# Transfers on ScalarE's queue, a fifth accumulator, bias additions and a down product placed earlier in a fused graph-and-attention layer

## The chip, the cores and the metric

The kernel runs on one core of a Trainium2 chip. The metric is device time in microseconds (us) for one execution of the whole program, as the median of several runs. Lower is better.

## What is computed

The layer takes 8192 nodes of 512 features and 131072 weighted edges, sorted by destination. Three branches share one normalized input. This is the reference, cut to its core:

```python
xn = _layernorm(x)
gnn = segment_sum(edge_weight[:, None] * (xn @ Wg.T)[src], dst, 8192)
# mix: attention with exponential features, linear in the number of nodes, then an MLP
h = layernorm(xn, g1, be1)
q, k, v = split(h @ Wqkv + bqkv)                      # 8 heads of 64
qp = exp(q @ Pmat - max) / 16 ; kp = exp(k @ Pmat - max) / 16      # 256 features
attn = (qp @ (kp.T @ v)) / (qp @ (sum(kp) + 1e-6))
y = xn + attn @ Wproj + bproj
mix = y + gelu(layernorm(y, g2, be2) @ W1 + b1) @ W2 + b2
x = x + gnn + mix
# last: a block with two lower triangular 512 x 512 matrices
x = x + gelu(_layernorm(x) @ tril(F1).T + fb1) @ tril(F2).T + fb2
```

## The kernel before

The 8192 rows are cut into 16 chunks of 512 rows (4 tiles of 128). The program has three phases. Phase A makes q, k, v, the projected rows `h_d` that the edges will gather, and sums kp.T v over all chunks. Phase B goes over the chunks again and finishes the attention and the MLP. Phase C is the triangular block. The change is in phase B. Its chunks 1 to 14 are one hardware loop; chunks 0 and 15 stand alone. Large products are made of three fp16 matmuls (high and low parts, `PARTS`), so a product over 512 inner elements takes 12 matmuls.

The edge sum runs through phase B as a filler. A **segment** is 256 edges: GpSimd gathers their rows from `h_d` into a ring of five, TensorE multiplies them with two one-hot tiles (`seg` in the tensor program, 6 matmuls at L1646), and VectorE adds the product to an accumulator (`seg_sum`, L1198) and makes the one-hot tiles of the segment two further on (`make_oh`, two instructions at L1187). TensorE thus waits at L1646 for L1187 of two segments ago. There are 40 segments in a chunk, and `SEG_FULL` says how many stand at each place that `SEG_AT` names; `fill(place)` issues them. Chunk 15 has 16.

Each engine has an order written out by hand. One pass of TensorE over a chunk is: eight `feature` products (L1722 and the turned maxima at L1727), four `att_product` (32 matmuls, L1736), four `att_turn` (L1744), the projection (L1792 and its last part L1798), transposes of the normalized rows (L1515), and eight `up` products (L1457). Between them stand the four `down` products of the chunk before (two halves of 12 matmuls at L1655, with a segment between the halves). VectorE takes each down product into a row tile (`take_down`, L1242); the rows 0 and 1 of it lie in `x1`, the rows 2 and 3 in `y23`. After the projection VectorE does `norm_rows`: it adds the product to the rows (L1219), makes the statistics and an inverse root by 9 small steps, and writes `shift` (L1230); VectorE then writes two of the normalized tiles and ScalarE two (L796). The transposes wait for all four. Banks of PSUM are used in the order of `b_orders`: a product takes the bank of the one four before it. So feature 3 can't start before the down product 0 has been taken, and before the change down product 2 needs the projected tile 0 to be taken.

SyncE's program has all transfers of phase B but one (the residual rows `in_x` into `z2`, L802, on ScalarE's queue). For every segment it waits until the sum is made, loads two numbers (L512, L513), and, where a block of 64 nodes ends, stores the accumulator to `agg_d` (L502); otherwise it waits until the stores so far have landed. Then it raises `acc_saved` (L520), for which `seg_sum` waits. With `AR` accumulators the sum of segment s waits for the save of segment s - AR + 1. Between these saves stand four transfers of the chunk, each behind its own wait: `store_y` (L486, waits for the down product 1 of the chunk before), `load_q` (L478), `load_xn` (L482) and `store_y3` (L490). The queue takes its instructions in order.

`add_b2` (L1249, L1250) adds the bias of the MLP to the rows of the chunk before ahead of `down_step(0)`. At L1314 the projection's bias is added to `xnb`.

Of the kernel before, what the change touches and what calls it, by code (L numbers as in the profile page):

```python
# [30 lines left out]
P = 128  # L31
# [8 lines left out]
NT = 4  # L40
# [21 lines left out]
AR = 4  # L62
# [10 lines left out]
assert GROUPS % GS == 0 and SEG % AR == 0 and SEG_LAST % AR == 0 and GT % SUP == 0  # L73
# [35 lines left out]
def b_orders(first=False, last=False):  # L109
# [3 lines left out]
    mm = feature(0, 1) + down(0) + feature(2, 3) + down(1) + feature(4) + [("a", 0)] + feature(5)  # L113
    mm += feature(6) + [("a", 1)] + feature(7) + [("a", 2), ("a", 3)] + some("proj") + down(2) + down(3)
# [18 lines left out]
SEG_AT = ("f1 d0 m0 f3 n0 d1 m1 f4 f5 n1 f6 f7 n2 n3 p0 p1 p2 p3 d2 d3 y h0 h1 h2 h3 u0 u1 u2 u3 u4 u5 u6 u7").split()  # L133
SEG_FULL = (1, 1, 1, 1, 2, 1, 1, 1, 1, 2, 1, 1, 2, 2) + (1,) * 7 + (0, 1, 1, 1) + (1, 2) * (JB // 2)
# [16 lines left out]
def build(nc, x, src, dst, ew, wgT, wqkv, bqkv, pmat, wproj, bproj, w1, b1, w2, b2, g1, be1, g2, be2,  # L151
# [15 lines left out]
    with ExitStack() as ctx:  # L167
# [6 lines left out]
        def layer(area, size):  # L174
# [140 lines left out]
            g_lo f2_full out_made qk_hi qk_lo v_made ga_hi ga_lo za_full za_hi za_lo g1_made pe_bias nm_made mt_full mt_made rows_made""".split()  # L315
# [8 lines left out]
         f1_full, g_tmp, g_hi, g_lo, f2_full, out_made, qk_hi, qk_lo, v_made, ga_hi, ga_lo, za_full, za_hi, za_lo, g1_made, pe_bias, nm_made, mt_full, mt_made, rows_made) = S.values()  # L324
# [73 lines left out]
        def _(sp):  # L398
# [81 lines left out]
            def load_xn(i):  # L480
                sp.wait_ge(x1_made, i * NT + NT)
                sp.dma_start(xnb, xn_v[:, (i + 1) % CHUNKS, :, :]).then_inc(xnb_loaded, 16)  # L482

            def store_y(i):
                sp.wait_ge(y_made, i * NT + 2)
                sp.dma_start(y_v[:, i, 0:2, :], x1[:, 0:2, :]).then_inc(y_stored, 16)  # L486
# [4 lines left out]
            load_q(0)  # L491
            load_xn(0)

# [11 lines left out]
            def flush(i, start, stop):  # L505
                if start == stop:
                    return
                with sp.Fori(start // AR, stop // AR) as r:
                    for a in range(AR):
                        s = (i - B1) * SEG + (r * AR + a)  # L510
                        hold(sp, acc_made, s + (ACC_CREDIT + 1))
                        up = sp.value_load(block_of[0:1, 0, bass.ds(s, 1)], min_val=0, max_val=2 * BLOCKS - 1)  # L512
                        down = sp.value_load(block_of[0:1, 1, bass.ds(s, 1)], min_val=0, max_val=2 * BLOCKS - 1)  # L513
                        for u, flagged in ((0, up), (1, down)):
                            with sp.If(flagged > BLOCKS - 1):
                                hold(sp, agg_stored[u], flagged * 16)
                                store_block(u, flagged, a)
                            with sp.If(flagged < BLOCKS):
                                hold(sp, agg_stored[u], flagged * 16 + AGG_CREDIT)
                        sp.sem_inc(acc_saved, 1)  # L520
# [1396 lines left out]
```

## Time and profile before

| | |
|---|---|
| median of 3 runs | 4009.29 us (4008.51 to 4022.38) |
| the profiled execution | 4012.4 us, span 4010.7 us |
| phase A, from the start | about 1590 us |
| phase B | about 1590 to 3740 us |
| phase C | about 3740 us to the end |
| TensorE busy | 3555.1 us (89%) |
| VectorE busy | 2433.4 us (61%) |
| ScalarE busy | 1208.6 us (30%) |
| GpSimd busy | 2158.7 us (54%) |
| mean granted TensorE clock | 0.936 of 2.4 GHz |

The busy time of TensorE includes the stretches at half clock, in which its matmuls take twice as long. The granted clock of a stretch is a mean over two levels, 1.0 (2.4 GHz) and 0.5 (1.2 GHz): a mean of 0.94 says that 12% of the time was at half clock. One pass of the loop of phase B (a "chunk" below) can be followed by the issue of `in_x` at L802, which comes once in each: 1782.5 us in chunk 1 and 3570.1 us in chunk 14, 13 passes later.

### The profile page before, as it was taken

What the parts mean: (1) busy time and instruction counts of PE and PEld (TensorE: products, weight loads), DVE (VectorE), ACT (ScalarE), POOL (GpSimd) and SP (SyncE); (2) the same over time, 40 slices, a digit from 0 to 9 for tenths busy, and PEclk for the clock granted to TensorE, in tenths of its full rate; (3) what the DMA queues carried; (4) which work ended last, traced back from release to release, by engine and by line L of the source; (5) the groups of instructions that cost most, each with busy time, mean ns of one, the idle gap of its engine ahead of it and who ended that gap; (6) DMA issues with size and microseconds to landing.
All of it is one profiled execution on the core that took longest, in us unless ns stands there. A gap on an engine that the chain in (4) does not pass through costs nothing.

```text
span 4010.7 us, 80213 instructions
## 1 busy us (share of the span) xinstructions
PE 3555.1 (89%) x20662; PEld 1820.4 (45%) x20662; DVE 2433.4 (61%) x5411; ACT 1208.6 (30%) x2194; POOL 2158.7 (54%) x2217
## 2 busy tenths in 40 slices
PE   6379998999999998899899998988988999989899
PEld 2235544554545554444444434443443444345455
DVE  5655555555555544466676666667666756675676
ACT  0233334333333332211221221122112212222676
POOL 1207777777777777555555555555555655552000
PEclk9689999999999998898899899899999989999999
DMA  2111111121111111366666566556666656664353
GB/s 82 58 64 55 55 55 45 45 66 45 55 55 44 55 45 44 106 207 179 185 199 207 176 184 203 182 179 213 197 190 187 212 187 188 190 211 158 137 202 137
DMA packets 244392, 529.78 MB, mean 132 GB/s; under 512 B 78421, under 2 KB 78549, under 8 KB 239513
## 3 DMA queue, kind: packets, MB, share of 16 engines
q0 software_dynamic: 124928, 303.70, 26.3%
q1 hardware_dynamic: 110616, 205.18, 14.4%
q10 hardware_dynamic: 8448, 16.78, 1.2%
q14 instruction: 296, 2.42, 0.2%
q8 instruction: 104, 1.70, 0.2%
HBM read 420.83 MB, written 104.66 MB: 131 GB/s over the span
## 4 chain that ended last, share of the span: by engine, by line
PE 47%; issue 18%; DVE 16%; SPq 8%; DMA 5%; ACT 4%; DVEq 2%; ACTq 0%
PE ps L1457 18%; PE ps L1558 6%; DMA agg_d<-arena 4%; PE ps L1736 4%; PE ps L1646 4%; PE ps L1655 3%; SPq L513 3%; PE ps L1869 3%; SPq L512 3%; DVE nmax L1265 2%; DVE arena L1187 1%; PE ps L1534 1%; DVE slots L1072 1%; DVE nmax L1129 1%; PE ps L1547 1%
## 5 line engine op out<-in xcount | busy, mean ns | idle before, releaser
L658 POOL DMA_INDIRECT arena<-h_d,slots x1152 | 1112.2, 965 | 869.4 <-PE ps L1646 561.8
L650 POOL DMA_INDIRECT slots_d<-edge x1024 | 1005.8, 982 | 467.7 <-issue 334.8
L1198 DVE SCALAR_TENSOR_TENSOR arena<-arena,keep,ps 128x512 f32<-128x512 f32 x576 | 429.0, 745 | 407.8 <-SPq L520 252.6
L1646 PE MATMUL ps<-arena 128*64 128x512 f16 x3456 | 500.3, 408 | 90.5 <-DVE arena L1187 90.0
L1457 PE MATMUL ps<-arena 128*128 128x512 f16 x1536 | 362.1, 390 | 30.4 <-ACT arena L743 28.9
L1457 PE MATMUL ps<-arena,w_s 128*128 128x512 f16 x1536 | 357.6, 384 | 23.8 <-DVE arena L1343 22.4
L1655 PE MATMUL ps<-w_s,arena 128*128 128x512 f16 x1536 | 355.3, 384 | 16.8 <-DVE arena L1219 15.2
L1187 DVE SCALAR_TENSOR_TENSOR arena<-lane_ids,slots 128x128 f16<-128x128 f32 x1156 | 352.3, 347 | 0.2 <-DVE slots L1359 0.2
L773 ACT ACTIVATE arena<-ps 128x512 f32<-128x512 f32 x256 | 138.7, 595 | 611.7 <-PE ps L1727 611.6
L1646 PEld LDWEIGHTS ps<-arena 128*64 128x64 f16 x3456 | 161.1, 113 | 336.6 <-DVE arena L1187 149.2
L1736 PEld LDWEIGHTS ps<-kv,arena 128*128 128x128 f32 x2048 | 293.1, 232 | 26.1 <-ACT arena L773 16.9
L1736 PE MATMUL ps<-kv,arena 128*128 128x65 f32 x2048 | 301.2, 317 | 0.0
L1558 PE MATMUL ps<-arena 128*128 128x65 f32 x2048 | 261.9, 290 | 11.7 <-DVE kv L1092 11.7
L1558 PEld LDWEIGHTS ps<-arena 128*128 128x128 f32 x2048 | 253.0, 205 | 24.9 <-issue 17.8
L1457 PEld LDWEIGHTS ps<-arena 128*128 128x128 f16 x1536 | 147.1, 101 | 224.8 <-ACT arena L743 38.7
L1457 PEld LDWEIGHTS ps<-arena,w_s 128*128 128x128 f16 x1536 | 141.8, 99 | 230.7 <-issue 46.3
L1655 PEld LDWEIGHTS ps<-w_s,arena 128*128 128x128 f16 x1536 | 143.6, 99 | 223.4 <-issue 40.9
L1072 DVE TENSOR_REDUCE slots<-ps 128x4 f32<-128x512 f32 x256 | 175.5, 686 | 103.9 <-PE ps L1547 99.1
L743 ACT ACTIVATE arena<-ps,nmax 128x256 f32<-128x256 f32 x512 | 196.6, 479 | 119.2 <-DVE nmax L1129 119.2
L1129 DVE TENSOR_REDUCE nmax<-ps 128x2 f32<-128x512 f32 x256 | 161.5, 683 | 108.5 <-PE ps L1534 108.5
L765 ACT ACTIVATE arena<-ps,b1c 128x512 f32<-128x512 f32 x128 | 87.9, 687 | 400.4 <-PE ps L1457 400.4
L1457 PE MATMUL ps<-arena,slots 128*128 128x512 f16 x768 | 180.3, 385 | 28.7 <-ACT arena L743 28.7
(235 smaller groups left out, 4530.0 us busy)
## 6 DMA issues: line engine op xcount, KB each, us to landing
arena<-h_d,slots POOLq DMA_INDIRECT x1152
arena<-qT_d SPq DMA_DIRECT2D x17, 1024.0 KB
arena<-xn_d SPq DMA_DIRECT2D x17, 1024.0 KB, 5.5
agg_d<-arena SPq DMA_DIRECT2D x129, 128.0 KB
arena<-in_x SPq DMA_DIRECT2D x16, 1024.0 KB
xn_d<-arena SPq DMA_DIRECT2D x16, 1024.0 KB, 4.3
qT_d<-arena SPq DMA_DIRECT2D x16, 1024.0 KB, 3.9
h_d<-arena SPq DMA_DIRECT2D x16, 1024.0 KB
```

What stands on the lines that cost most here:

```text
L650: pool.indirect_dma_start(out=slots_d, out_offset=bass.IndirectOffsetOnAxis(ap=addr[:, c:c + 1], axis=0), in_=rec[:, c, :], in_offset=None ...
L658: pool.indirect_dma_start(out=ring[:, gr % GS, t, :], out_offset=None, in_=h_d, in_offset=bass.IndirectOffsetOnAxis(ap=slots[:, gr * GT + ...
L743: ins = a.activation(kp[:, h % 2, t, e * NF:(e + 1) * NF], mm_bank(MM_A["e", m])[:, e * NF:(e + 1) * NF], ACT.Exp, bias=nmax[:, m, e:e + 1])
L1072: vec.tensor_reduce(pos[:, r * SORT_COLS:(r + 1) * SORT_COLS], ps[:, RANK_BANK, :].rearrange("p (b c) -> p c b", c=SORT_COLS), X, ALU.max)\
L1129: vec.tensor_reduce(nmax[:, m, :], mm_bank(MM_A["e", m]).rearrange("p (e f) -> p e f", e=2), X, ALU.max, negate=True).then_inc(max_made, 1)
L1187: last = vec.scalar_tensor_tensor(oh[:, b * SUP + t, :, :], lane_ids[:, :].unsqueeze(1).broadcast_to([P, 2, LANES]), slots[:, bass.ds(c, 1 ...
L1198: vec.scalar_tensor_tensor(acc[:, k % AR, :], acc[:, (k - 1) % AR, :], keep[:, bass.ds(s, 1)], ps[:, SEG0 + k % 2, :], ALU.mult, ALU.add). ...
L1457: ins = mm(bank, lhs[p], rhs[q], start=start and c == 0, stop=c == n - 1)
L1558: ins = mm(ps[:, KV_BANK, r * VW:(r + 1) * VW], kp[:, h % 2, t // 2 * 2 + e, f:f + P], v[:, t, 2 * h + e, :], start=t == 0, stop=t == NT - 1)
L1646: ins = mm(ps[u * LANES:(u + 1) * LANES, SEG0 + k % 2, :], oh[:, k % 2 * SUP + u, p, :], ring[:, gr % GS, k % GSUP * SUP + u, q * D:(q + 1 ...
L1655: ins = mm(bank, gT[:, p, j, t * P:(t + 1) * P], w2_s[:, q, j, :], start=j == 0 and c == 0, stop=j == JB - 1 and c == len(PARTS) - 1)
L1736: ins = mm(att_out[:, t // 2, t % 2 * 2 + e, :], qpT[h % 2][:, 2 * f + e, t * P:(t + 1) * P], kv[:, 2 * h + e, f, :], start=f == 0, stop=f ...
```

## The change

The four transfers of a chunk leave SyncE's program. ScalarE now issues them: the store of rows 0 and 1 and the load of q behind its last feature exponential, the load of `xnb` behind the normalized tiles, and the store of rows 2 and 3 behind the copies of the transposes, ahead of `in_x`. SyncE has only the saves, in one inner loop of five instead of five loops of four. `AR` goes from 4 to 5. `add_b2` becomes two: `add_b2_late` (rows 2 and 3) ahead of `down_step(1)`, and `add_b2_taken` (rows 0 and 1) behind the product has been taken, with a semaphore of its own, `yb_made`, for the store. The addition to `xnb` moves ahead of the first division. `down_step(2)`, with its segment, moves from behind the projection to between the attention products 1 and 2.

```diff
-AR = 4
+AR = 5
-    mm = feature(0, 1) + down(0) + feature(2, 3) + down(1) + feature(4) + [("a", 0)] + feature(5)
-    mm += feature(6) + [("a", 1)] + feature(7) + [("a", 2), ("a", 3)] + some("proj") + down(2) + down(3)
+    mm = feature(0, 1) + down(0) + feature(2, 3) + down(1) + feature(4) + [("a", 0)] + feature(5) + down(2)
+    mm += feature(6) + [("a", 1)] + feature(7) + [("a", 2), ("a", 3)] + some("proj") + down(3)
...
-            def load_q(i):
-                sp.wait_ge(exp_made, (i + 1) * MS + CHUNKS * MS)
-                sp.dma_start(qTb.rearrange("p h k n -> p (h k n)"), qT_v[:, (i + 1) % CHUNKS, :]).then_inc(qb_loaded, 16)
...
-            def b_chunk(i, count):
-
-                f1, f2, f3, f4 = (seg_before(count, p) // AR * AR for p in ("m1", "f7", "d2", "y"))
-                flush(i, 0, f1)
-                store_y(i - 1)
-                flush(i, f1, f2)
-                load_q(i)
-                flush(i, f2, f3)
-                load_xn(i)
-                flush(i, f3, f4)
-                store_y3(i - 1)
-                flush(i, f4, count)
-            with sp.Fori(B1, CHUNKS - 1) as i:
-                b_chunk(i, SEG)
-            b_chunk(CHUNKS - 1, SEG_LAST)
+            with sp.Fori(B1, CHUNKS - 1) as i:
+                with sp.Fori(0, SEG // AR) as r:
+                    for a in range(AR):
+                        flush_at(i, r, a)
...
                     if u in (9, 13):
                         att_high(i, (u - 9) // 4)
+                if not first:
+                    hold(act, yb_made, i)
+                    act.dma_start(y_v[:, i - 1, 0:2, :], x1[:, 0:2, :]).then_inc(y_stored, 16)
+                if not last:
+                    hold(act, exp_made, i * MS + (CHUNKS * MS + MS))
+                    act.dma_start(qTb.rearrange("p h k n -> p (h k n)"), qT_v[:, i + 1, :]).then_inc(qb_loaded, 16)
                 att_high(i, 2)
...
+                if not last:
+                    hold(act, x1_made, i * NT + NT)
+                    act.dma_start(xnb, xn_v[:, i + 1, :, :]).then_inc(xnb_loaded, 16)
                 for k in range(KB):
                     act.wait_ge(tr_full, i * KB + (k + 1))
                     a.activation(h2T[:, 0, k, :], ps[:, TR0 + k % 2, :], ACT.Copy).then_inc(hi_made, 1)
+                if not first:
+                    hold(act, y_made, i * NT)
+                    act.dma_start(y_v[:, i - 1, 2:NT, :], y23).then_inc(y3_stored, 16)
                 act.dma_start(z2, x_v[:, i, :, :]).then_inc(xres_loaded, 16)
...
-            def add_b2(i):
+            def add_b2_late(i):
 
                 hold(dve, y0_made, i * NT + NT)
-                row = brow[:, 1, :].unsqueeze(1).broadcast_to([P, 2, D])
-                vec.tensor_tensor(x1[:, 0:2, :], x1[:, 0:2, :], row, ALU.add)
-                link(vec.tensor_tensor(y23, y23, row, ALU.add))
+                link(vec.tensor_tensor(y23, y23, b2_rows, ALU.add))
+
+            def add_b2_taken(i):
+
+                hold(dve, y_made, i * NT + 2)
+                vec.tensor_tensor(x1[:, 0:2, :], x1[:, 0:2, :], b2_rows, ALU.add).then_inc(yb_made, 1)
```

The new order shows at three places. The first is VectorE at the start of a chunk in the loop, before and after. L1198 is the sum of a segment, L1187 its one-hot tiles, L1249 and L1250 the two additions of `add_b2`, L1242 the taking of the down product 0. In the changed kernel these lines are 1190, 1179, 1242 (and 1247) and 1234.

```order
667 L341 ISA
668 L1249 TENSOR_TENSOR arena<-arena,brow 128x1024
669 L1250 TENSOR_TENSOR arena<-arena,brow 128x1024
...
673 L1198 SCALAR_TENSOR_TENSOR arena<-arena,keep,ps 128x512
...
675 L1187 SCALAR_TENSOR_TENSOR arena<-lane_ids,slots 128x128
...
677 L1187 SCALAR_TENSOR_TENSOR arena<-lane_ids,slots 128x128
...
680 L1242 SCALAR_TENSOR_TENSOR arena<-ps,arena 128x512
```

```order
666 L1179 SCALAR_TENSOR_TENSOR arena<-lane_ids,slots 128x128
...
669 L1190 SCALAR_TENSOR_TENSOR arena<-arena,keep,ps 128x512
...
671 L1179 SCALAR_TENSOR_TENSOR arena<-lane_ids,slots 128x128
...
673 L1179 SCALAR_TENSOR_TENSOR arena<-lane_ids,slots 128x128
...
676 L1234 SCALAR_TENSOR_TENSOR arena<-ps,arena 128x512
```

The two additions no longer stand between the first segment and the product's taking; only a segment does.

The second is TensorE in the same loop, behind the attention product 1 and its two segments. L1655 is half a down product, L1646 a segment, L1722 the feature product 6.

```order
 L1646 MATMUL ps<-arena 64x512 x6
+L1713 REGISTER_ALU
+L1655 MATMUL ps<-w_s,arena 128x512 x12
+L1642 REGISTER_ALU
+L1646 MATMUL ps<-arena 64x512 x6
+L1655 MATMUL ps<-w_s,arena 128x512 x12
 L1713 REGISTER_ALU x2
 L1722 MATMUL ps<-arena,pbd 128x512 x6
```

The down product 2, with the segment between its halves, has come here; behind the projection one such product is left.

The third is ScalarE's program of the changed kernel from the last feature exponential (L753) to the Gelu's table. L757 copies an attention tile, L782 writes the two normalized tiles, L790 copies the transposes.

```order
322 L753 ACTIVATE arena<-ps 128x512
323 L774 ISA
324 L774 DMA y_d<-arena 128x2x512
325 L341 ISA
326 L777 ISA
327 L777 DMA arena<-qT_d 128x4096
...
332 L782 ACTIVATE arena<-arena,shift,rstd 128x512 x2
...
335 L787 DMA arena<-xn_d 128x4x512
...
338 L790 ACTIVATE arena<-ps 128x512 x2
...
340 L793 DMA y_d<-arena 128x2x512
...
342 L794 DMA arena<-in_x 128x4x512
```

Before, only the last of these five transfers stood in ScalarE's program; now it also follows a store of 512 KB that is issued just ahead of it.

## Rows read from the trace of the kernel before

**Rows 1.** The page: the profiled execution.

```profile
span 4010.7 us, 80213 instructions
```

**Rows 2.** Stretches: start and end, length, busy time per engine, granted clock, DMA share, GB/s.

```profile
1782.50:3570.10 1787.60, 1614.27 (x9416) 775.36 (x9414) 1181.52 (x2627) 366.70 (x625) 1002.04 (x1041) 0.94 0.63 193
2194.20:2332.60 138.40, 126.90 (x728) 62.33 (x726) 91.04 (x203) 28.22 (x49) 77.04 (x81) 0.91 0.63 191
2890.50:3023.80 133.30, 118.08 (x728) 55.03 (x726) 90.65 (x203) 28.24 (x49) 76.79 (x81) 0.99 0.65 198
2381.00:2400.00 19.00, 15.72 (x77) 9.56 (x77) 9.95 (x20) 2.17 (x4) 6.62 (x7) 0.66 0.34 95
2454.00:2470.00 16.00, 13.61 (x71) 5.42 (x69) 12.79 (x39) 1.52 (x2) 4.74 (x5) 1.00 0.48 147
```

**Rows 3.** Waits over 13 chunks, 1782.5 to 3570.1: total us, times, longest.

```profile
DVE arena L1198 <- SPq L520: 239.0, 146, 5.3
...
DVE rden L1289 <- PE ps L1736: 96.3, 37, 5.4
PE ps L1646 <- DVE arena L1187: 84.6, 88, 3.2
...
PE ps L1722 <- DVE arena L1242: 37.7, 13, 3.8
...
PE ps L1457 <- DVE arena L1343: 18.0, 13, 1.4
...
PE ps L1655 <- DVE arena L1219: 15.2, 9, 2.6
...
PE ps L1515 <- DVE arena L1343: 7.9, 13, 0.6
```

**Rows 4.** The same view of one chunk's up products, 2334 to 2374.

```profile
PE ps L1646 <- DVE arena L1187: 2.4, 4, 0.7
```

**Rows 5.** SyncE's own waits over the same 13 chunks.

```profile
SPq L486 <- DVE arena L1242: 134.8, 13, 13.6
SPq L342 <- DMA agg_d<-arena: 65.5, 57, 5.7
```

**Rows 6.** The chain of waits: SyncE's first load for two segments running.

```profile
2295.84 0.27 SPq L512
...
2298.27 0.27 SPq L512
```

**Rows 7.** Timeline at a chunk's start: start, us, engine, line, what [idle before, releaser].

```profile
2378.28 0.75 DVE L1198 SCALAR_TENSOR_TENSOR arena<-arena,keep,ps 128x512 f32<-128x512 f32 x1 [3.64 <-SPq L520]
...
2381.14 1.23 DVE L1249 TENSOR_TENSOR arena<-arena,brow 128x1024 f32<-128x1024 f32 x1 [1.59 <-issue]
...
2384.22 0.75 DVE L1198 SCALAR_TENSOR_TENSOR arena<-arena,keep,ps 128x512 f32<-128x512 f32 x1 [0.72 <-DVE arena L1250]
...
2385.41 0.69 DVE L1242 SCALAR_TENSOR_TENSOR arena<-ps,arena 128x512 f32<-128x512 f32 x1
...
2386.15 0.82 PE L1722 MATMUL ps<-arena,pbd 64*128 64x512 f16 x6 [3.28 <-DVE arena L1242]
```

**Rows 8.** Timeline: the addition to `xnb`.

```profile
2273.51 2.29 DVE L1314 TENSOR_TENSOR arena<-arena,brow 128x2048 f32<-128x2048 f32 x1
```

**Rows 9.** Timeline from the projection's last part to the first up product.

```profile
2311.07 2.76 PE L1798 MATMUL ps<-wproj_s,arena 128*128 128x512 f16 x12
2314.93 2.76 PE L1655 MATMUL ps<-w_s,arena 128*128 128x512 f16 x12 [1.10 <-DVE arena L1219]
...
2334.54 2.76 PE L1457 MATMUL ps<-arena,w_s 128*128 128x512 f16 x12 [1.38 <-DVE arena L1343]
...
2314.19 1.28 DVE L1219 SCALAR_TENSOR_TENSOR arena<-ps,arena 128x512 f32<-128x512 f32 x2
...
2323.75 1.52 ACT L796 ACTIVATE arena<-arena,shift,rstd 128x512 f32<-128x512 f32 x2 [23.14 <-DVE shift L1230]
```

**Rows 10.** The tile `in_x`: from issue to landing, over all its transfers.

```profile
DMA to landing us min/median/max: 5.3/11.0/13.7
```

More of the change, by code:

```diff
@@ L72 @@
 PBD_CLEARED, EARLY_CONSTS, ALL_CONSTS = 1, 14, 22
-assert GROUPS % GS == 0 and SEG % AR == 0 and SEG_LAST % AR == 0 and GT % SUP == 0
+assert GROUPS % GS == 0 and SEG % AR == 0 and GT % SUP == 0
 OWN, RANK_UNIT = 32768.0, 8.0
@@ L473, in _ @@
             sp.dma_start(xnb, xn_v[:, 0, :, :]).then_inc(xnb_loaded, 16)
-            def load_q(i):
-                sp.wait_ge(exp_made, (i + 1) * MS + CHUNKS * MS)
-                sp.dma_start(qTb.rearrange("p h k n -> p (h k n)"), qT_v[:, (i + 1) % CHUNKS, :]).then_inc(qb_loaded, 16)
-            def load_xn(i):
-                sp.wait_ge(x1_made, i * NT + NT)
-                sp.dma_start(xnb, xn_v[:, (i + 1) % CHUNKS, :, :]).then_inc(xnb_loaded, 16)
             def store_y(i):
-                sp.wait_ge(y_made, i * NT + 2)
+                sp.wait_ge(yb_made, i + 1)
                 sp.dma_start(y_v[:, i, 0:2, :], x1[:, 0:2, :]).then_inc(y_stored, 16)
@@ L503, in store_block @@
                     .then_inc(agg_stored[u], 16)
[L505 to L508, printed above, removed]
-                    for a in range(AR):
[L510 to L520, printed above, removed]
@@ L536, in _, with flush_at @@
-            b_chunk(CHUNKS - 1, SEG_LAST)
+            def flush_at(i, r, a):
+                s = (i - B1) * SEG + (r * AR + a)
+                hold(sp, acc_made, s + (ACC_CREDIT + 1))
+                up = sp.value_load(block_of[0:1, 0, bass.ds(s, 1)], min_val=0, max_val=2 * BLOCKS - 1)
+                down = sp.value_load(block_of[0:1, 1, bass.ds(s, 1)], min_val=0, max_val=2 * BLOCKS - 1)
+                for u, flagged in ((0, up), (1, down)):
+                    with sp.If(flagged > BLOCKS - 1):
+                        hold(sp, agg_stored[u], flagged * 16)
+                        store_block(u, flagged, a)
+                    with sp.If(flagged < BLOCKS):
+                        hold(sp, agg_stored[u], flagged * 16 + AGG_CREDIT)
+                sp.sem_inc(acc_saved, 1)
@@ L538, in y_load @@
+            with sp.Fori(B1, CHUNKS - 1) as i:
+                with sp.Fori(0, SEG // AR) as r:
+                    for a in range(AR):
+                        flush_at(i, r, a)
+            with sp.Fori(0, SEG_LAST // AR) as r:
+                for a in range(AR):
+                    flush_at(CHUNKS - 1, r, a)
+            for a in range(SEG_LAST % AR):
+                flush_at(CHUNKS - 1, SEG_LAST // AR, a)
             def y_load(c):
@@ L550, in out_store @@
                 sp.dma_start(out_v[:, c, :, :], x2b[:, c % YR, :, :]).then_inc(out_stored[c % YR], 16)
[L552 to L553 removed]
+            sp.wait_ge(qb_loaded, 16 * CHUNKS)
+            sp.wait_ge(xnb_loaded, 16 * CHUNKS)
             sp.wait_ge(z2_made, CHUNKS * NT)
@@ L1303, in b_chunk @@
                 fill("f1")
-                if not first:
-                    add_b2(i - 1)
                 down_step(0)
@@ L1315, in b_chunk @@
                     .then_inc(xb_made, 1)
+                divide(0)
+                fill("n0")
+                if not first:
+                    add_b2_late(i - 1)
+                down_step(1)
+                fill("m1")
                 fill("f4")
                 att_low(0)
+                if not first:
+                    add_b2_taken(i - 1)
                 fill("f5")
@@ L1320, in b_chunk @@
                 fill("n1")
+                down_step(2)
                 fill("f6")
@@ L1414, in _ @@
             low(flat(f1_s[:, 1]), flat(f1_raw), flat(f1_s[:, 0]), ffn_low)
-            add_b2(last)
+            add_b2_late(last)
             take_down(last, 0)
@@ L1420, in _ @@
             take_down(last, 1)
+            add_b2_taken(last)
             root(0)
@@ L1773, in b_chunk @@
                 fill("n1")
+                down_step(2)
                 feature(6)
```

19 lines of the change are left out of this document (5 added, 14 removed).

## The prediction, made before the changed kernel ran

> **What bounds the kernel now.** I read the stretches first. The change lies in phase B, whose loop has 14 passes; 13 of them are in the first of [rows 2]: 1787.6 us, 137.5 us a chunk, with TensorE busy for 1614.3 us. So TensorE works 124.2 us of a chunk and is idle for 13.3 us. Nothing else is near that share: VectorE 1181.5 us, GpSimd 1002.0 us, ScalarE 366.7 us. TensorE is the engine to follow, and what it can gain is of two kinds: idle time, and the time that it spends at half clock.
>
> The granted clock of the 13 chunks is 0.94, which is 0.06 x 2 x 137.5 = 16.5 us a chunk at half clock. What a microsecond at half clock costs, two chunks with the same 728 matmuls tell [rows 2]. One is busy for 126.90 us at 0.91 (24.9 us at half clock), the other for 118.08 us at 0.99 (2.7 us). The difference is 8.8 us for 22.2 us, or 0.40 us each: less than half, since some work there isn't bound by the array. So 16.5 us at half clock cost 6.6 us a chunk.
>
> The idle time comes from the waits [rows 3], divided by 13 chunks. TensorE waits 6.5 us for one-hot tiles (L1187), 2.9 us for the down product 0 to be taken (L1242), 1.2 us ahead of the down product 2 (L1219), 0.6 us between the transposes and 1.4 us ahead of the first up product (L1343): 12.6 us; 0.7 us are smaller waits. Of the 6.5 us, 2.4 us are four short waits among the up products [rows 4], which the change doesn't touch. The other 4.1 us have a cause further back: VectorE waits 239.0 us for SyncE's saves (18.4 us a chunk) [rows 3]. SyncE in turn stands for 134.8 us, 10.4 us a chunk, in front of the store of y, which waits for the down product 1 [rows 5]. Behind it in the queue are the saves. SyncE is slow besides: a save without a store takes 2.43 us [rows 6], 97 us for 40, and the landings of the stores hold it for another 5.0 us a chunk [rows 5].
>
> **The change part by part.** All is per chunk.
>
> *Additions ahead of down product 0.* The chunk's first segment on VectorE starts at 2378.28, the additions at 2381.14, the next segment at 2384.22, the taking at 2385.41 to 2386.10; TensorE resumes at 2386.15 after 3.28 us [rows 7]. From 2381.14 on, 3.1 us go away. The hole of 1.59 us ahead of the additions has no releaser, and I leave it in place for the segment that now stands there. The taking ends at 3.0 us earlier, 2383.0, and TensorE began to wait at 2382.9. Bounds for the wait that remains: nothing, or the whole 1.6 us once more. I take 0.6 us, so 2.9 becomes 0.6.
>
> *The two new places of the additions, and the one to `xnb`.* 1.2 us each [rows 7] and 2.3 us [rows 8], all on VectorE. The first and the third stand around the first division, where VectorE waits for attention products (96.3 us over the 13 chunks, 7.4 us a chunk [rows 3]); the other stands behind an attention tile. Cost nothing: 4.7 us are covered by 7.4. If that cover is gone they reach TensorE through the one-hot tiles, 4.7 us at the most.
>
> *SyncE's queue and the fifth accumulator.* The 10.4 us in front of the store go away, and a sum may now be one segment further ahead. From the chunk's start to the projection's end there are 23 segments, in about 62 us of TensorE's work without the stalls, 2.7 us each; a save is 2.43 us, with its share of the landings 2.43 + 5.0/40 = 2.6 us. SyncE keeps pace there, but only just. Bounds: all of the 4.1 us go, or half of them stay. I take all of it, since the stall itself is behind the store, and SyncE will have one segment of slack more.
>
> *Transfers on ScalarE.* Five issues instead of one, well under 1 us each by my estimate. ScalarE is busy for 28 of 137 us [rows 2]; the pair behind the last exponential comes before a wait for TensorE, the others too. Cost nothing. But `in_x` is now behind a 512 KB store in the same queue. It lands a median 11.0 us after its issue, at the most 13.7 [rows 10], and VectorE wants it some 12.4 us after (in the passes on time, an estimate from the distance of L802 to its reader). The issue comes about 0.5 us later. Bounds: no wait, or the store's half of the bytes first, 5.5 us later, a wait of 4.6 us. Both transfers were in flight together before as well, so I take the lower side: 0.7 us.
>
> *Down product 2 moved.* This is the part that costs. From the projection's last part at 2311.07 to the first up product at 2334.54 are 23.5 us, with idle of 1.10, 0.6 and 1.38 us [rows 9, 3]: 20.4 us of work. The product taken out, with its segment, is twice 2.7 us and 0.8 us [rows 9]: 6.2 us. So 14.2 us remain to cover the same chain: the normalization takes from 2314.19 to the end of the second tile at 2325.27, 11.1 us [rows 9], and the first up product comes 9.3 us behind it. In that 9.3 us VectorE has one segment (1.2 us) and one taking (0.6 us) less [rows 7], so 7.5 us. Where does the normalization start? In this chunk 3.1 us behind the projection's last part, since VectorE was late; it can't be below 0.9 us; with the last segment done on time I take 1.7 us. The up product then comes at 1.7 + 11.1 + 7.5 = 20.3 us. Idle there: 20.3 - 14.2 = 6.1 us, where it was 3.2 us. In one piece it is the wait for the normalized tiles: ready at 12.8 us, TensorE done with the projection, one product and two segments at 2.7 + 6.2 + 0.8 = 9.7 us, so 3.1 us at L1515, and the rest between the transposes.
>
> *Half clock.* The falls of the clock follow stalls: around the stall of 3.28 us the granted clock is 0.66 over 19 us [rows 2, 7], 12.9 us at half. But a stretch with 2.4 us idle behind a projection has 1.00 [rows 2]. The two stalls of 2 to 4 us at the chunk's start and behind down product 1 go, and the new one of 3.1 us comes. Bounds: 0 and 12.9 us. I take 9 us, nearer the row whose stall is as long. 16.5 becomes 9: 7.5 x 0.40 = 3.0 us gained.
>
> *Sum.* Idle after: 0.6 + 2.4 + 6.1 + 0.7 (small) + 0.7 (`in_x`) = 10.5 us, 2.8 us less than 13.3. With the clock 5.8 us; times 14 chunks 81 us. Chunks 0 and 15 have the new stall without most of the gains, and I put them at nothing together. The profiled execution took 4012.4 us, for a span of 4010.7 [rows 1], and lies 3 us over the median, within the runs shown; I don't correct for that. 4012.4 - 81 = 3931 us.
>
> **The rivals.**
> - *The clock stays up behind the new stall,* as the row with 1.00 says [rows 2]. Then 2.8 + 6.6 = 9.4 us a chunk, 3881 us. Against: 3.1 us is longer than 2.4, and short waits follow it. 0.17.
> - *SyncE stays behind.* Half of the 4.1 us stays (2.0), and the normalization starts as late as in [rows 9] (1.4): 3.4 us more a chunk, 3979 us. For: 2.6 against 2.7 us. Against: a fifth accumulator. 0.10.
> - *Two falls of the clock* in a chunk, 24 us at half: 15 x 0.40 = 6 us more, 4015 us, no change. For: idle of 6.1 us in 20 us of work, in three pieces. The Trainium skill, "TensorE: Matmul & The Clock Gate", section "A second HAM failure mode: psum-queue depth-cycling", tells of a kernel whose frequent small gaps between groups of matmuls made the clock swing; it would speak for this case. 0.10.
> - *`in_x` lands late: slower.* VectorE stands at the first residual addition, and TensorE behind it at the one-hot tiles. 4.6 us instead of 0.7, and a fall of the clock of 12.9 us for it (5.2 us): 9.1 us more a chunk, 127 us, 4058 us. It decides from a wait of about 2.5 us on, a landing at 14.4 us. For: the maximum of 13.7 us [rows 10] without anything ahead. Against: the bytes in flight are the same. 0.08.
> - *The move of the transfers gives nothing.* If what holds VectorE back isn't the store's wait but something that goes with the bytes, the 4.1 us and the late start (1.4) stay, and the half clock stays at 16.5 us: 10.5 + 5.5 - 13.3 = 2.7 us more than before, 4050 us, slower. Against: 10.4 us in front of L486 [rows 5] is a wait for VectorE, not for a transfer. The Trainium skill, "DMA: Bandwidth & Descriptors", section "Issuing engines are not separate DMA queues", says that transfers from all issuing engines share the same 16 DMA engines, and that spreading them saves only sequencer time; by it alone this is the case. 0.04.
>
> **How the numbers follow.** Forecast 0.45 (its own range 3905 to 3960), the rivals 0.49 as given, 0.06 for others, half of them faster. About 0.5%, or 20 us, is what can be told from no change. Faster: 0.45 + 0.17 + 0.10 + 0.03 = 0.75. Same: 0.10 and 0.03 for others: 0.13. Slower: 0.08 + 0.04 = 0.12. The range from 3870 to 4020 us holds the forecast and the first three rivals, 0.82.
>
> **What the profile would show.** Right: the wait L1722 for the taking falls from 2.9 to under 1 us; VectorE's wait for SyncE falls from 18 to under 5 us a chunk; a wait of about 3 us at the first transposes in each chunk; a granted clock of 0.96 or 0.97 in the loop; a period near 131.7 us. Wrong: a clock of 0.99 and more, or of 0.92; a wait for `in_x` of over 2.5 us; a wait for SyncE over 10 us a chunk.

## The result

The changed kernel takes 3870.66 us (median of 4 runs, 3859.94 to 3881.66), against 4008.9 us before (median of 4, 3994.82 to 4022.38). The ratio is 0.9656, with a 95% interval of 0.9611 to 0.9701: 138 us faster. The forecast was 81 us faster and 3931 us; the measured time lies at the lower edge of the range, 3870 to 4020 us. The profiled execution took 3859.94 us, the fastest of the four; it lies 152 us under the profiled execution before (4012.4 us), and that difference, not the 138 us between the medians, is what the rows below account for.

First the page of the changed kernel, its span and the granted clock in 40 slices of time. The digits for phase B begin at about the seventeenth slice.

```profile
span 3858.2 us, 80139 instructions
...
...
PEclk9689999999999999799999999999999999999999
```

The clock is 9 in all slices of phase B but its first. Next the stretches, which answer to [rows 2]: 13 passes of the loop (between issues of `in_x`, now at L794), and 19 us around the new stall.

```profile
1774.60:3415.80 1641.20, 1536.37 (x9412) 728.72 (x9412) 1182.55 (x2628) 367.64 (x624) 1023.38 (x1041) 0.98 0.70 209
2393.00:2412.00 19.00, 14.22 (x72) 6.37 (x71) 13.03 (x36) 6.45 (x9) 9.15 (x11) 0.82 0.74 229
```

A chunk takes 126.2 us, where it took 137.5. TensorE is busy for 118.2 us of it (124.2 before) and idle for 8.1 us (13.3 before). At a mean clock of 0.98 it is at half clock for about 5 us (16.5 before); added up from the trace without rounding, it is 5.8 us (17.1 before). So the 11.3 us come from both accounts in like parts: 5.3 us of idle time and 6.0 us of faster matmuls. Over the 13 passes they are 146 of the 152 us. VectorE's work, 91 us a chunk, is what it was.

Now the waits over these 13 chunks, to be held against [rows 3]. L1190 is the sum of a segment (L1198 before), L1179 its one-hot tiles, L1234 the taking of a down product, L782 ScalarE's normalized tiles, L1342 the low parts, L506 SyncE's save.

```profile
DVE rden L1286 <- PE ps L1736: 67.2, 39, 2.1
PE ps L1515 <- ACT arena L782: 48.7, 13, 3.8
DVE arena L1190 <- SPq L506: 44.5, 37, 3.9
PE ps L1646 <- DVE arena L1179: 33.6, 52, 1.7
PE ps L1457 <- DVE arena L1342: 12.3, 12, 1.2
...
DVE arena L1257 <- DMA arena<-in_x: 3.5, 5, 1.2
PE ps L1722 <- DVE arena L1234: 3.4, 7, 1.0
PE ps L1515 <- DVE arena L1342: 1.8, 4, 0.5
```

The wait for down product 0 has gone from 37.7 to 3.4 us, the one for one-hot tiles from 84.6 to 33.6 us, and VectorE's wait for SyncE from 239.0 to 44.5 us. A new row stands second: TensorE waits at the first transposes for ScalarE's normalized tiles, 13 times in 13 chunks, 3.7 us each. SyncE's own waits, which answer to [rows 5], show why the saves are on time: nothing of the chunk's other work is left in its queue.

```profile
SPq L342 <- DVE arena L1190: 139.0, 73, 8.1
SPq L342 <- DMA agg_d<-arena: 80.8, 73, 5.2
```

SyncE now waits mostly for the sums that it is to save. Before, it stood for 134.8 us in front of a store.

The start of a chunk, as in [rows 7]: VectorE's first segments, the taking, and what stands before the first division (L1305 is the addition to `xnb`).

```profile
2327.05 0.75 DVE L1190 SCALAR_TENSOR_TENSOR arena<-arena,keep,ps 128x512 f32<-128x512 f32 x1 [1.78 <-issue]
...
2328.24 0.68 DVE L1234 SCALAR_TENSOR_TENSOR arena<-ps,arena 128x512 f32<-128x512 f32 x1
...
2331.54 0.75 DVE L1190 SCALAR_TENSOR_TENSOR arena<-arena,keep,ps 128x512 f32<-128x512 f32 x1 [1.44 <-SPq L506]
...
2332.73 2.28 DVE L1305 TENSOR_TENSOR arena<-arena,brow 128x2048 f32<-128x2048 f32 x1
2334.93 0.20 DVE L1286 RECIPROCAL rden<-ps 128x8 f32<-128x8 f32 x1
```

The hole without a releaser has stayed, 1.78 us ahead of the second segment. The taking starts at 2328.24 and TensorE's feature product 3 at 2329.07, without a wait:

```profile
2328.00 0.82 PE L1722 MATMUL ps<-arena,pbd 64*128 64x512 f16 x6
2328.75 0.39 PE L1727 MATMUL ps<-arena 32*128 32x512 f16 x2
2329.07 0.82 PE L1722 MATMUL ps<-arena,pbd 64*128 64x512 f16 x6
```

And the stretch behind the projection, TensorE first, then ScalarE (as [rows 9]).

```profile
2385.22 2.76 PE L1799 MATMUL ps<-wproj_s,arena 128*128 128x512 f16 x12
...
2391.28 2.76 PE L1655 MATMUL ps<-w_s,arena 128*128 128x512 f16 x12
2393.97 0.84 PE L1646 MATMUL ps<-arena 128*64 128x512 f16 x6
2398.55 1.97 PE L1515 MATMUL ps<-ident,arena 128*128 128x128 f32 x8 [3.74 <-ACT arena L782]
2400.45 1.49 PE L1646 MATMUL ps<-arena 128*64 128x512 f16 x6
...
2406.79 1.47 PE L1457 MATMUL ps<-arena,w_s 128*128 128x512 f16 x6 [1.04 <-DVE arena L1342]
```

```profile
2397.70 0.80 ACT L782 ACTIVATE arena<-arena,shift,rstd 128x512 f32<-128x512 f32 x1
...
2405.22 0.40 ACTq L793 DMA_DIRECT2D y_d<-arena  x1
2405.78 0.38 ACTq L794 DMA_DIRECT2D arena<-in_x  x1
```

TensorE is done with one down product and two segments at 2394.8 and stands until the last normalized tile at 2398.5. Behind the stall six segment matmuls take 1.49 us instead of 0.84: this is the half clock, one fall in each chunk, where there were mostly two. Short stretches say where it lies:

```profile
2393.00:2396.00 3.00, 1.81 (x11) 0.55 (x9) 1.56 (x10) 0.00 (x0) 1.43 (x3) 1.00 0.52 139
2396.00:2398.00 2.00, 0.00 (x0) 0.00 (x0) 1.47 (x5) 1.02 (x2) 1.60 (x2) 0.86 0.40 115
2402.00:2404.00 2.00, 2.00 (x10) 0.94 (x10) 1.51 (x4) 0.60 (x1) 0.94 (x1) 0.50 0.56 214
2406.00:2408.00 2.00, 1.21 (x6) 0.60 (x7) 1.92 (x5) 1.28 (x1) 1.39 (x3) 1.00 0.80 285
```

The clock falls inside the stall, at about 2397.4, and is back at about 2404.2: 6.8 us, of which 1.1 us pass while TensorE stands. Over the 13 chunks the fall lasts 6.8 us nine times and 3.4 us four times.

### The profile page after: what moved, and what is told of

It reads as the page before. It is cut to its first block, busy times and chain, and to the rows that moved or that the text cites. A ratio compares the mean times of both kernels' runs of the same rounds, so it can differ in the third digit from the quotient of the medians.

```text
span 3858.2 us, 80139 instructions
## 1 busy us (share of the span) xinstructions
PE 3466.7 (90%) x20662; PEld 1766.6 (46%) x20662; DVE 2433.6 (63%) x5411; ACT 1209.6 (31%) x2194; POOL 2179.2 (56%) x2217
## 4 chain that ended last, share of the span: by engine, by line
PE 62%; DVE 15%; issue 12%; ACT 4%; DMA 3%; DVEq 2%; SPq 1%; ACTq 0%
PE ps L1457 19%; PE ps L1646 8%; PE ps L1558 7%; PE ps L1736 6%; PE ps L1655 5%; PE ps L1793 3%; PE ps L1869 3%; DVE nmax L1262 2%; PE ps L1722 2%; DMA arena<-in_x 2%; PE ps L1534 1%; DVE nmax L1121 1%; DVE slots L1064 1%; DVE arena L1179 1%; PE ps L1547 1%
## 5 line engine op out<-in xcount | busy, mean ns | idle before, releaser
L638 POOL DMA_INDIRECT arena<-h_d,slots x1152 | 1135.3, 985 | 700.1 <-PE ps L1646 397.5
L1190 DVE SCALAR_TENSOR_TENSOR arena<-arena,keep,ps 128x512 f32<-128x512 f32 x576 | 427.8, 743 | 268.9 <-PE ps L1646 176.5
L1646 PE MATMUL ps<-arena 128*64 128x512 f16 x3456 | 480.5, 396 | 36.9 <-DVE arena L1179 36.9
L1655 PE MATMUL ps<-w_s,arena 128*128 128x512 f16 x1536 | 352.2, 380 | 1.2 <-DVE arena L1342 1.2
L1179 DVE SCALAR_TENSOR_TENSOR arena<-lane_ids,slots 128x128 f16<-128x128 f32 x1156 | 350.6, 344 | 0.2 <-DVE slots L1358 0.2
L753 ACT ACTIVATE arena<-ps 128x512 f32<-128x512 f32 x256 | 138.6, 595 | 532.2 <-PE ps L1727 524.5
L1646 PEld LDWEIGHTS ps<-arena 128*64 128x64 f16 x3456 | 158.3, 111 | 268.7 <-DVE arena L1179 97.3
L1736 PEld LDWEIGHTS ps<-kv,arena 128*128 128x128 f32 x2048 | 236.8, 194 | 19.2 <-ACT arena L753 18.7
L1736 PE MATMUL ps<-kv,arena 128*128 128x65 f32 x2048 | 243.9, 278 | 0.0
L1655 PEld LDWEIGHTS ps<-w_s,arena 128*128 128x128 f16 x1536 | 141.6, 98 | 201.5 <-issue 37.0
## 6 DMA issues: line engine op xcount, KB each, us to landing
arena<-in_x ACTq DMA_DIRECT2D x16, 1024.0 KB, 10.7
```

Of the source, the lines that this page charges most:

```text
L638: pool.indirect_dma_start(out=ring[:, gr % GS, t, :], out_offset=None, in_=h_d, in_offset=bass.IndirectOffsetOnAxis(ap=slots[:, gr * GT + ...
L1179: last = vec.scalar_tensor_tensor(oh[:, b * SUP + t, :, :], lane_ids[:, :].unsqueeze(1).broadcast_to([P, 2, LANES]), slots[:, bass.ds(c, 1 ...
L1190: vec.scalar_tensor_tensor(acc[:, k % AR, :], acc[:, (k - 1) % AR, :], keep[:, bass.ds(s, 1)], ps[:, SEG0 + k % 2, :], ALU.mult, ALU.add). ...
L1646: ins = mm(ps[u * LANES:(u + 1) * LANES, SEG0 + k % 2, :], oh[:, k % 2 * SUP + u, p, :], ring[:, gr % GS, k % GSUP * SUP + u, q * D:(q + 1 ...
L1655: ins = mm(bank, gT[:, p, j, t * P:(t + 1) * P], w2_s[:, q, j, :], start=j == 0 and c == 0, stop=j == JB - 1 and c == len(PARTS) - 1)
L1736: ins = mm(att_out[:, t // 2, t % 2 * 2 + e, :], qpT[h % 2][:, 2 * f + e, t * P:(t + 1) * P], kv[:, 2 * h + e, f, :], start=f == 0, stop=f ...
```

## Experiments

All eleven ran beside runs of the kernel before. The times, and the account of one chunk from each profile over the same 13 passes (idle time and half-clock time added up from the trace):

| kernel | median us | ratio to before, 95% | period | idle | at half clock |
|---|---|---|---|---|---|
| before | 4008.9 | | 137.5 | 13.3 | 17.1 |
| changed | 3870.66 | 0.9656 (0.9611 to 0.9701) | 126.2 | 8.1 | 5.8 |
| down product 2 back | 3800.75 | 0.9494 (0.9432 to 0.9556) | 122.6 | 6.4 | 0.3 |
| four accumulators | 3860.32 | 0.9642 (0.9579 to 0.9705) | 126.3 | 8.4 | 5.2 |
| additions back | 3950.07 | 0.9885 (0.9815 to 0.9954) | 132.7 | 10.4 | 14.9 |
| transfers back on SyncE | 4057.01 | 1.0129 (1.0062 to 1.0196) | 139.9 | 17.5 | 16.8 |
| transfers on ScalarE alone | 3901.22 | 0.9727 (0.9688 to 0.9766) | 130.2 | 9.2 | 10.8 |
| down product 2 moved alone | 4055.02 | 1.0111 (1.0073 to 1.0150) | 140.5 | 14.3 | 22.3 |
| down back, segments first | 3792.26 | 0.9452 (0.9413 to 0.9492) | 121.5 | 5.1 | 0.5 |
| down back, four accumulators | 3823.07 | 0.9536 (0.9489 to 0.9582) | 123.9 | 7.2 | 1.3 |
| changed, once more | 3865.27 | 0.9646 (0.9611 to 0.9680) | | | |
| `in_x` ahead of the store | 3863.34 | 0.9647 (0.9612 to 0.9681) | | | |
| addition to `xnb` back | 3862.27 | 0.9656 (0.9616 to 0.9695) | | | |

**The down product 2 back behind the projection.**

```diff
                 fill("n1")
-                down_step(2)
                 fill("f6")
...
                 norm_rows(i)
+                down_step(2)
                 down_step(3)
```

> The changed kernel with the down product 2 back behind the projection; all else as changed. Theory (the move costs time, the rest of the change gains it): in the changed kernel TensorE waits 3.75 us a chunk at the first transposes and runs some 6 us a chunk at half clock behind it. Both go; the waits ahead of the transposes and the up products return to 0.6 and 1.4 us. Idle 7.9 -> about 5.5 us, half clock -> near 0, period 126.2 -> about 121.5 us, total about 3860 - 65 = 3795 us for the profiled run (ratio to before about 0.945). Rival (the move gives SyncE's saves the time they need): 22 segments then fall in 56 us, 2.5 us each against 2.6 us for a save; VectorE's wait for SyncE grows from 3.6 us a chunk to 10 or more, TensorE waits at L1646 again, and the period stays at 126 us or goes above.

Measured: 3800.75 us, 70 us faster than the changed kernel. The stretch of 13 passes and its waits:

```profile
1771.70:3365.00 1593.30, 1510.08 (x9412) 716.28 (x9412) 1177.40 (x2629) 366.97 (x625) 1023.67 (x1041) 1.00 0.70 216
```

```profile
DVE arena L1190 <- SPq L506: 50.8, 50, 3.5
PE ps L1646 <- DVE arena L1179: 36.2, 52, 2.8
...
PE ps L1646 <- DMA arena<-h_d,slots: 9.6, 11, 1.6
```

The wait for the normalized tiles is gone from the list and the clock is 1.00. VectorE's wait for SyncE rises from 44.5 to 50.8 us only: the rival, that the move gives the saves their time, falls. What is new is small: 9.6 us of TensorE's waits are for gathered rows. Idle time falls by 1.7 us a chunk and the busy time, with the clock, by 2.0 us. So the moved product was a loss inside a gain.

**Four accumulators.** The edit is `AR = 4`, nothing else.

> The changed kernel with four accumulators instead of five. Theory (what held VectorE back was the store of y in front of the saves, not the number of accumulators): VectorE waits for SyncE some 2 to 4 us a chunk more than the 3.6 us of the changed kernel, and little of it reaches TensorE: period 126.2 -> 126 to 127.5 us, total +0 to +18 us. Rival (the fifth accumulator carries the gain): 4 us a chunk return at L1646 with a fall of the clock, period 131 us or more, total +70 us.

Measured: 3860.32 us, within the noise of the changed kernel. VectorE waits 63.9 us for SyncE over 13 chunks instead of 44.5, and TensorE's wait at L1646 is 33.3 us, as before the edit.

```profile
DVE arena L1190 <- SPq L506: 63.9, 46, 3.6
...
PE ps L1646 <- DVE arena L1179: 33.3, 52, 1.8
```

The fifth accumulator does nothing in the changed kernel.

**Both bias additions back ahead of down product 0.**

```diff
                 fill("f1")
+                if not first:
+                    add_b2_late(i - 1)
                 down_step(0)
...
                 att_low(0)
-                if not first:
-                    add_b2_taken(i - 1)
```

Here `add_b2_late` adds to all four tiles, and the store waits for `y_made` again.

> The changed kernel with both bias additions of the MLP back in one place ahead of down product 0; the transfers stay on ScalarE. Theory: the wait for the taking of down product 0 returns from 0.3 to about 2.9 us a chunk, and with it a fall of the clock of 3 to 14 us at half clock (mean 9): 2.6 + 3.6 = 6.2 us a chunk, period about 132.5 us, total about +87 us (3945 us). Rival (the wait was only as long as it was because SyncE was late at a chunk's start): the wait returns to under 1 us, period 126 to 127 us, total +0 to +15 us.

Measured: 3950.07 us, 79 us slower than the changed kernel. The wait of TensorE for the taking, here L1720, is back at 3.0 us a chunk, and the clock with it (the same 13 passes, granted clock 0.94):

```profile
PE ps L1513 <- ACT arena L782: 44.1, 13, 3.4
PE ps L1720 <- DVE arena L1234: 39.1, 13, 3.6
```

```profile
1773.80:3498.90 1725.10, 1590.07 (x9412) 756.93 (x9412) 1187.83 (x2629) 367.49 (x624) 1022.24 (x1041) 0.94 0.66 199
```

Of the 6.5 us a chunk only 2.3 us are idle time; 9 us more at half clock make up the rest. The rival, that SyncE's lateness had made this wait, falls.

**The transfers back in SyncE's queue.**

```diff
-            with sp.Fori(B1, CHUNKS - 1) as i:
-                with sp.Fori(0, SEG // AR) as r:
...
+                f1, f2, f3, f4 = (seg_before(count, p) // AR * AR for p in ("m1", "f7", "d3", "y"))
+                flush(i, 0, f1)
+                store_y(i - 1)
+                flush(i, f1, f2)
+                load_q(i)
+                flush(i, f2, f3)
+                load_xn(i)
+                flush(i, f3, f4)
+                store_y3(i - 1)
+                flush(i, f4, count)
```

> The changed kernel with the four transfers of a chunk back in SyncE's queue, at the places they had among the saves; five accumulators, the additions and the down product as changed. Theory (the queue is the cause of the stall behind down product 1): SyncE stands some 10 us or more a chunk in front of the store of y, VectorE's wait for it rises from 3.6 to 12 us or more a chunk, a stall of 1 to 3 us returns behind down product 1 with a fall of the clock: 3 to 8 us a chunk, total +40 to +110 us. Rival (the fifth accumulator alone is enough cover): VectorE waits more, TensorE does not; period within 1 us of 126.2, total within 15 us.

Measured: 4057.01 us, 186 us slower than the changed kernel and slower than the one before: more than expected. SyncE's waits, and those of VectorE and TensorE, over 13 chunks (L490 is the store of rows 2 and 3, L486 that of rows 0 and 1, L1527 the transposes, L1354 the low parts):

```profile
SPq L490 <- DVE arena L1246: 106.9, 13, 8.3
SPq L486 <- DVE arena L1259: 68.6, 13, 7.7
...
SPq L478 <- ACT arena L777: 45.4, 13, 5.7
SPq L482 <- DVE arena L1223: 33.6, 13, 3.4
```

```profile
DVE arena L1202 <- SPq L516: 346.0, 192, 6.0
PE ps L1658 <- DVE arena L1191: 84.8, 89, 3.9
PE ps L1527 <- DVE arena L1354: 54.8, 13, 5.0
PE ps L1527 <- ACT arena L800: 48.7, 13, 3.8
```

SyncE stands 19.6 us a chunk in front of four transfers. VectorE's wait for it (L1202) rises from 44.5 to 346.0 us, and TensorE's for one-hot tiles (L1658) is back at its value of before, 84.8 us. The rival, that the fifth accumulator is cover enough, falls.

But the edit did more than put the transfers back, and its first row is one that the kernel before does not have at all. The places in the queue are rounded down to multiples of `AR` (`// AR * AR` above). With 24 segments ahead of it, the store of rows 2 and 3 stands behind 24 saves with four accumulators, as before, but behind 20 with five: four saves now wait behind a store that waits for the taking of the down product 3. The kernel with `AR = 4` in this queue, below, has the product at the same place and no wait at L490. TensorE's wait between the transposes, 4.2 us a chunk here, is 6.0 us over all 13 chunks there. So a part of the 186 us belongs to this rounding; how large a part no run separates, as the two kernels differ in the additions too.

**The transfers on ScalarE as the one large change.** The changed kernel with `AR = 4`, the additions back, and the product back (both diffs above); the addition to `xnb` keeps its new place.

> The kernel before with the transfers on ScalarE as the one large change (and the addition to xnb at its new place): four accumulators, the other additions ahead of down product 0, down product 2 behind the projection. Theory: the stall behind down product 1 and the waits for late saves go (4.1 us at L1646 and 1.2 us at L1655 a chunk, with some 7 us of half clock, 2.8 us), the wait of 2.9 us for down product 0 and its fall of the clock stay. About 8 us a chunk, 112 us: 3895 us, ratio 0.972. Rival (the parts only work together): above 3950 us.

Measured: 3901.22 us, ratio 0.9727, as expected to 6 us; VectorE's wait for SyncE falls from 239.0 to 102.9 us. The wait for the taking remains, 40.1 us over 13 chunks.

**The down product 2 moved as the one large change.** The kernel of the fourth experiment with `AR = 4` and the additions back.

> The kernel before with down product 2 moved as the one large change (and the addition to xnb at its new place): transfers in SyncE's queue, four accumulators, the other additions ahead of down product 0. Theory: every stall of before stays, and the wait at the first transposes comes on top with the half clock behind it; SyncE now stands in front of the store of rows 2 and 3 until the taking that follows the normalization, with the saves behind it. 4 to 8 us a chunk more than before: 4065 to 4120 us, ratio 1.015 to 1.03. Rival (the move spreads the segments and helps a late SyncE): within 20 us of before.

Measured: 4055.02 us, ratio 1.0111 with an interval of 1.0073 to 1.0150: slower, 10 us less than the lower end expected. Against the kernel before the idle time rises by 1.0 us a chunk and the half-clock time by 5.2 us. The rival falls. One step of the expectation missed: SyncE does not stand in front of the store of rows 2 and 3. What grew is its wait in front of the load of `xnb`, from 29.2 to 65.1 us over the 13 chunks.

**Segments ahead of the residual addition, with the product back.**

```diff
-                        if part == "up" and k % 2:
-                            add_x(i, k // 2)
                         fill(part[0] + str(k))
+                        if part == "up" and k % 2:
+                            add_x(i, k // 2)
```

> The changed kernel with down product 2 behind the projection (as in the first experiment, 3801 us), and among the up products VectorE does the segments ahead of the residual addition instead of behind it. Theory: the four waits of 0.5 to 0.7 us at L1646 among the up products are for one-hot tiles that stand behind that addition of 0.6 us; they go: 2.3 us a chunk, about 32 us: 3769 us. Rival: VectorE is the bound there, so the addition delays the next low part or maximum instead, and the time is within 8 us of 3801 us.

Measured: 3792.26 us, 8.5 us below the first experiment, a difference within the intervals of the two ratios. The waits over 13 chunks say that neither theory was whole:

```profile
PE ps L1646 <- DVE arena L1179: 14.3, 28, 2.3
PE ps L1669 <- DVE arena L1269: 12.8, 13, 1.0
```

The one-hot waits fall from 36.2 to 14.3 us, so they were indeed behind the addition; 7.8 us come back at L1669, where TensorE waits for the scaled maxima (5.0 us before). The period is 1.1 us shorter. It is the lowest median measured.

**Four accumulators, with the product back.** The first experiment with `AR = 4`.

> The changed kernel with down product 2 behind the projection and four accumulators. With five the period was 122.3 us and VectorE waited 3.9 us a chunk for SyncE. Theory: where 22 segments follow each other at 2.5 us, a save at 2.6 us falls behind by some 2 us, and one accumulator less takes one save's time (2.4 us) of cover: VectorE waits 2 to 4 us a chunk more, and 1 to 2 us of it reaches TensorE at L1646 (+14 to +30 us over 3801 us). Rival (the fifth accumulator does nothing here either): within 8 us of 3801 us.

Measured: 3823.07 us, 22 us over the 3800.75 us with five. VectorE waits 117.7 us for SyncE instead of 50.8. Of TensorE's waits one row grows from 36.2 us and one is new:

```profile
DVE arena L1190 <- SPq L506: 117.7, 81, 5.2
PE ps L1646 <- DVE arena L1179: 42.0, 56, 2.8
...
PE ps L1655 <- DVE arena L1211: 8.2, 6, 2.8
```

So the fifth accumulator is worth about 0.5% where the segments follow each other closely, and nothing with the product moved between them. The intervals of the two ratios overlap; the period, 123.9 against 122.6 us, and the waits point the same way.

**The changed kernel once more, and two small edits to it.** The first of these is the measure for the other two: 3865.27 us.

> The changed kernel once more, as the measure for the two runs beside it on the same chip: 3860 to 3882 us, period of the loop 126 us.

In the second the two lines that issue the store of rows 2 and 3 and `in_x` are exchanged.

> The changed kernel with in_x issued ahead of the store of rows 2 and 3 instead of behind it. In the changed kernel VectorE waits for in_x 3.5 us over 13 chunks, 0.3 us a chunk. Theory (the bytes in flight are the same, the order in one queue matters little): the wait goes, 0.1 to 0.3 us a chunk, time within 6 us of the changed kernel. Rival (the order decides, and the landing moves by the store's half of the bytes): the landing's median falls from 10.7 to under 8 us, and the store's landing or the waits for it rise.

Measured: 3863.34 us, no difference. The landing of `in_x` falls from a median of 10.7 us to 8.7, of all stores of y it rises from 4.4 to 5.4 us. But the changed kernel's second profile, taken beside this one, has 9.8 and 4.4 us, so that about 1 us of the first difference is scatter. The rival asked for a median under 8 us, which didn't come. The rows of the two kernels, changed first:

```profile
DMA to landing us min/median/max: 5.9/10.7/12.4
```

```profile
DMA to landing us min/median/max: 5.7/8.7/10.2
```

In the third the addition to `xnb` goes back behind `fill("m1")`.

> The changed kernel with the addition to xnb back behind down product 1. Theory (2.3 us of VectorE are covered at either place, 67 us of waits for attention products stand in the new place over 13 chunks): time within 10 us of the changed kernel. Rival (at the old place it delays the one-hot tiles of the segment behind feature product 4, once the stall there is gone): 1 to 2.3 us a chunk at L1646 or L1744, +14 to +32 us.

Measured: 3862.27 us, no difference: 2.3 us of VectorE are free at both places.

**The parts, added up.** Each step is a difference between two measured kernels: transfers to ScalarE's queue (with the new place of the addition to `xnb`) 4008.9 to 3901.2, minus 108 us; the additions moved, 3901.2 to 3823.1, minus 78 us; the fifth accumulator, 3823.1 to 3800.8, minus 22 us; the down product 2 moved, 3800.8 to 3870.7, plus 70 us. The kernels ran on several chips; the kernel before had medians of 4005.2 to 4008.9 us on them, so the steps can be compared to a few us. The order matters: with the transfers still on SyncE the last step costs 46 us, and with the product moved the fifth accumulator is worth nothing.

## Why the prediction was right, and where its sum was short

The direction and the path were right, the size was not: 11.3 us a chunk went instead of 5.8, and the profiled execution lies 71 us under the forecast of 3931 us, which is about 13 times the difference. That the range held is luck: its lower end lies 0.7 us under the measured median, and the second measurement of the same kernel, 3865.27 us, is outside. Of the signs to look for, the three waits came as said; the period (126.2 us, not 131.7) and the clock (0.98, not 0.96 or 0.97) didn't.

- *TensorE bounds phase B, by idle time and by the clock.* Right. Both accounts moved, and nothing else took over.
- *Additions ahead of down product 0: a wait of 2.9 us becomes 0.6.* Right, it is 0.3 us (3.4 over 13 chunks). The hole of 1.6 to 1.8 us without a releaser stayed, as assumed.
- *Additions and the addition to `xnb` at nothing.* Right; VectorE's waits for attention products fell from 96.3 to 67.2 us, and with the addition to `xnb` at its old place the time is the same.
- *The queue: all of 4.1 us go.* Right. 33.6 us over 13 chunks are 2.6 us, of which 2.4 us are the four waits left alone. The credit that the text gave to the fifth accumulator beside it was not due in this kernel.
- *`in_x`: 0.7 us.* VectorE waits 3.5 us over 13 chunks, 0.3 us, and no row of TensorE's waits shows it. The lower side was the right one.
- *The moved down product costs.* Right in sign and place: the wait at the first transposes came, 3.7 us where 3.1 were expected, once a chunk. Its price was put too high: 2.9 us of idle time and up to 9 us at half clock behind it (3.6 us), 6.5 us together, against a measured 3.7 us a chunk (126.25 against 122.56): 1.7 us of idle time and 2.0 us of slower matmuls.
- *Half clock: 16.5 becomes 9 us, at 0.40 us each, 3.0 us.* This is the step that missed most: the busy time fell by 6.0 us a chunk. Half of the gap is the length. By the trace 17.1 us became 5.8, not 9, since the falls at the transposes lasted 3.4 or 6.8 us; the bound of 12.9 us came from a stall at the chunk's start. 11.3 us at 0.40 us are 4.5 us. The other half is the price, which is not one number. The first experiment, with 0.3 us at half clock, is busy for 116.16 us a chunk. The kernel before is busy for 8.01 us more with 16.8 us more at half clock, 0.48 us each; the changed kernel for 2.02 us more with 5.5 us more, 0.37 us each. So what went was dearer than what stayed. The 0.40 us came from two single chunks whose clock was rounded to hundredths; with the half-clock time of the trace, 20.5 us between them instead of 22.2, they give 0.43. The Trainium skill, "TensorE: Matmul & The Clock Gate", section "Terms", puts the penalty at the throttled time multiplied by the share of the clock that is lost. That would be 0.5 us here; the traces come out below it, 0.48 and 0.37 us.
- *Idle in the stretch behind the projection: 6.1 us.* Mis-sized too, 4.8 us (48.7 + 12.3 + 1.8 over 13). The start and the normalization came as worked out: in the chunk shown the tiles are ready 13.3 us behind the projection's last part (12.8 forecast). But the stretch up to the first up product took 21.6 us instead of 20.3, and TensorE was busy for 16.8 us of it instead of 14.2, as a part of its matmuls ran at half clock. So 2.6 us of slower matmuls made the stretch 1.3 us longer than worked out, and took 1.3 us from the idle time. This (1.3 us), the clock (3.0 us), `in_x` (0.7 us) and smaller waits make up the 5.5 us a chunk between 11.3 and 5.8.
- *The rivals.* The clock did not stay up, but its fall was short, so the time came out under even that rival's 3881 us. SyncE is not behind. Two falls a chunk didn't come, though there are still some seven short waits a chunk. The Trainium skill's section "A second HAM failure mode: psum-queue depth-cycling", on the same page, tells of a clock that swings with frequent small gaps; in the first experiment waits of 0.5 to 1.5 us stand at a clock of 1.00, so no run here shows it for gaps of this size. That the transfers' move gives nothing is refuted by two runs: alone it gives 108 us, and undone, with the store's place shifted, it costs 186. The Trainium skill, "DMA: Bandwidth & Descriptors", section "Issuing engines are not separate DMA queues", says that issuing on several engines saves only the time on the issuing sequencer, which it calls usually small. The landings agree with it, as they are hardly faster (`in_x` 11.0 and 10.7 us); but what was saved is the time in which SyncE stood in front of a transfer with other work behind it, and here that is not small.

What stays open is why a stall of 3.7 us brings 5.8 us at half clock at the transposes, and one of 3.0 us at the chunk's start some 9 us more in the third experiment. There, with the stall in all 13 chunks, single falls at the chunk's start last 3.4 or 13.7 us, and in two chunks there is none. The runs show it and don't explain it.

## What to carry to other kernels

In a queue that takes its work in order, ask of every wait what stands behind it: four transfers whose waits were for late work held up the saves behind them, and moving them to an engine that waits for the same work anyway was worth 2.7%. Judge each part of a bundle by itself: here one part of four cost 70 of the 208 us that the other three gave, and a second was worth something only without it. A stall of 2 to 4 us on TensorE has to be counted with the half clock behind it, and that price is best read against a kernel without falls of the clock, not from two chunks. And when a part of a bundle is put back, look whether a constant of another part, here `AR`, moves its place.

## What was not expected of the hardware

- A microsecond at half clock cost 0.48 us of busy time in the kernel before and 0.37 us in the changed one, where, in the chunk shown, the clock falls 1.1 us before the stall ends. Behind that stall a segment takes 1.49 us instead of 0.84, and the waits in the stretch are 1.3 us shorter than worked out for full clock.
- With no stall above about 2.8 us in its lists of waits the first experiment ran phase B at a granted clock of 1.00 over 13 chunks, with 6.4 us of idle time in each.
- Exchanging two transfers in one queue shifted the landing of the 1 MB load from 10.7 us (9.8 in a second profile) to 8.7 us and that of the stores of 512 KB from 4.4 to 5.4 us, with no change of the time.
